# Linear transformer: the order of ScalarE's work within a step, with the third feed-forward part ahead of the attention's copy

### What does this kernel compute?

```python
for i in range(DEPTH):                       # 6 layers, 8 heads of 16
    xn = _layernorm(x, ln1_w[i], ln1_b[i])
    q, k, v = heads(xn @ wq[i]), heads(xn @ wk[i]), heads(xn @ wv[i])
    q = softmax(q, axis=-1)                  # over the features of a head
    k = softmax(k, axis=-2)                  # over the tokens
    context = einsum('bhnd,bhne->bhde', k, v)
    attn = einsum('bhnd,bhde->bhne', q, context)
    x = attn @ wo[i] + bo[i] + x
    xn = _layernorm(x, ln2_w[i], ln2_b[i])
    hdn = xn @ w1[i]                         # 512 features
    hdn = where(hdn >= 0, hdn, 0.01 * hdn)
    x = hdn @ w2[i] + x
```

### What does the change do?

Two entries of ScalarE's list for a step change places. The copy of the turned queries (chunk `one`) comes ahead of the exponential of the queries (chunk `now`), where it came behind it. The two terms of the third feed-forward part (`raw(two, 2)`) come ahead of the copy of the attention's result, where they came behind it. No instruction is added or taken away, and the other engines' lists are as they were.

```diff
--- before.py
+++ after.py
@@ -3099,11 +3099,10 @@
                     features(hT1[:], now.attn(5 * P, 2), s_turn1, s_hT1, now)
                 if one.exists:
                     turned(T_BANK, k_tok[:], s_k_turn, s_k_tok, one)
-                if now.exists:
-                    exponential(q, s_q_less, s_q_exp, now)
                 if one.exists:
                     turned(T_BANK, qT[:], s_q_turn, s_qT, one)
                 if now.exists:
+                    exponential(q, s_q_less, s_q_exp, now)
                     exponential(k, s_k_less, s_k_exp, now)
                 if two.exists:
                     features(hT2[:], two.ffn(8 * P, 2), s_turn2, s_hT2, two)
@@ -3111,10 +3110,11 @@
                     raw(two, 1)
                 if now.exists:
                     values_out(now, one)
+                if two.exists:
+                    raw(two, 2)
                 if one.exists:
                     turned(C_BANK, aT[:], s_a, s_aT, one)
                 if two.exists:
-                    raw(two, 2)
                     raw(two, 3)
 
             steps(act, step, all_in(act))
```

### What does the profiler show before the change?

The page is one execution under the profiler, slowest core; times in us unless marked ns, Lnnn a source line. Parts: engine busy times, 40 slices in busy tenths (PEclk is TensorE's granted clock), DMA queues, the critical chain, the costliest instruction groups (busy, mean ns, idle before and its releaser), DMA issues. The chain is left out here.

```text
span 4222.4 us, 119937 instructions
## 1 busy us (share of the span) xinstructions
PE 3513.2 (83%) x44673; PEld 2457.0 (58%) x44674; DVE 2745.8 (65%) x6958; ACT 2380.1 (56%) x5931; POOL 2473.4 (59%) x2841
## 2 busy tenths in 40 slices
PE   8999959999999659698594899987679999787766
PEld 5666646666666547455363666664356666453444
DVE  6888856666666523476443788875778888663655
ACT  6777735555555334286121777764567777553633
POOL 6666656666666553475424666655456666755733
PEclk9999979999999879898697999998689999887968
DMA  2111010000000122101121111101011101000023
GB/s 69 37 32 37 27 66 5 7 10 10 5 7 2 48 64 75 51 18 43 53 74 52 47 32 37 37 22 48 2 38 32 37 32 37 2 2 6 2 82 94
DMA packets 90537, 145.81 MB, mean 35 GB/s; under 512 B 10112, under 2 KB 66816, under 8 KB 89664
## 3 DMA queue, kind: packets, MB, share of 16 engines
q1 hardware_dynamic: 79936, 119.72, 8.8%
q0 software_dynamic: 10240, 20.99, 1.6%
HBM read 109.61 MB, written 31.06 MB: 33 GB/s over the span
## 5 line engine op out<-in xcount | busy, mean ns | idle before, releaser
L2202 POOL TENSOR_TENSOR t_cross_E<-t_cross_E,t_cross_inverse 128x1028 f32<-128x1028 f32 x128 | 243.1, 1899 | 164.7 <-DVE t_cross_inverse L2475 164.7
L2202 POOL TENSOR_TENSOR e_cross_E<-e_cross_E,e_cross_inverse 128x1028 f32<-128x1028 f32 x128 | 243.1, 1900 | 160.7 <-DVE e_cross_inverse L2475 160.7
L2202 POOL TENSOR_TENSOR a_cross_E<-a_cross_E,a_cross_inverse 128x1028 f32<-128x1028 f32 x128 | 243.1, 1900 | 156.9 <-DVE a_cross_inverse L2475 156.9
L3011 PE MATMUL l_psum<-l_ffn_w,l_hidden 128*128 128x128 f32 x1536 | 218.1, 285 | 32.2 <-POOL l_hidden L2884 32.1
L3011 PEld LDWEIGHTS l_psum<-l_ffn_w,l_hidden 128*128 128x128 f32 x1536 | 190.7, 192 | 70.5 <-POOL l_hidden L2884 43.6
L3004 PE MATMUL l_psum<-l_hT,l_ffn_w 128*128 128x512 f32 x384 | 204.4, 635 | 0.9 <-ACT l_hT L3068 0.9
L2463 DVE TENSOR_REDUCE t_cross_negtop<-t_cross_psum 128x2 f32<-128x514 f32 x256 | 165.4, 688 | 49.5 <-PE t_cross_psum L2277 48.0
L2463 DVE TENSOR_REDUCE e_cross_negtop<-e_cross_psum 128x2 f32<-128x514 f32 x256 | 165.2, 687 | 43.3 <-PE e_cross_psum L2272 40.9
L2463 DVE TENSOR_REDUCE a_cross_negtop<-a_cross_psum 128x2 f32<-128x514 f32 x256 | 165.1, 687 | 40.6 <-PE a_cross_psum L2272 38.5
L2884 POOL TENSOR_TENSOR l_hidden<-l_hidden,l_less 128x512 f32<-128x512 f32 x96 | 122.0, 1293 | 94.0 <-ACT l_hidden L3092 94.0
L3165 DVE TENSOR_TENSOR inner<-l_psum,inner 128x512 f32<-128x512 f32 x48 | 33.2, 691 | 212.1 <-PE l_psum L2996 212.1
(11 more groups left out here) (755 smaller groups left out, 11750.3 us busy)
## 6 DMA issues: line engine op xcount, KB each, us to landing
a_cross_context<-context SPq DMA_DIRECT2D x32, 546.0 KB, 3.5
e_cross_context<-context SPq DMA_DIRECT2D x32, 546.0 KB, 3.5
t_cross_context<-context SPq DMA_DIRECT2D x32, 546.0 KB, 3.5
u_moe_weights<-pack_u_moe SPq DMA_DIRECT2D x1, 5633.0 KB
slots<-l_blank SPq DMA_DIRECT2D x6, 832.0 KB, 12.1
a_moe_x_slots<-slots SPq DMA_DIRECT2D x26, 192.0 KB
slots<-a_moe_y_slots SPq DMA_DIRECT2D x26, 192.0 KB
c_moe_x_slots<-slots SPq DMA_DIRECT2D x26, 192.0 KB
```

What stands on the lines that cost most here:

```text
L2202: pool.tensor_tensor(E[:, n % N], E[:, n % N], spread(inverse[:, n % 4], SK, 2), ALU.mult).then_inc(s_unit, 1)
L3011: last = pe.matmul(psum[:, D_BANK, t * P:(t + 1) * P], hidden[:, f, t * P:(t + 1) * P], c.ffn((NF + f) * P), start=(f == 0 and t == 0), st ...
```

### How fast was the old version?

| | |
|---|---|
| time, median of 3 runs | 4225.03 us (4223.93 to 4225.69) |
| profiled execution, time | 4224.2 us |
| profiled execution, span | 4222.4 us |
| linear transformer in the span | about 565 to 1440 us |
| busy from 565 to 1440 us | PE 797.75, VectorE 537.51, ScalarE 464.35, GpSimd 554.64 us |
| granted clock of PE there | 0.98 of full speed |

### What was predicted before the run?

The prediction took PE (TensorE) to set the pace in the linear transformer, at 17.52 us a step. Savings of 30 us from the down projections' wait and 1 us from the queries' copy led to 4194 us, range 4184 to 4203 us.

### Did it help?

The kernel needs nearly the same time, 0.35% less.

The kernel after takes 4212.25 us (median of 15 runs, 4206.56 to 4219.56), the kernel before 4226.53 us in its 15 runs. The ratio is 0.9965 with a 95% interval of 0.9958 to 0.9972, so 14.8 us are saved (11.8 to 17.8 us), about half of the forecast. Inside the linear transformer the traces show the same without the scatter of the rest: from the first addition of the attention's result to the last (48 of them, by their starts in the timeline) the kernel before takes 825.29 us (594.71 to 1420.00) and the kernel after 810.38 us (597.48 to 1407.86), 14.9 us less.

The account below looks back on a forecast made before the run.

Parts of the forecast that it names:

- TensorE waits for the third part, and ScalarE's order is why.: In the linear transformer, PE loses about 0.67 us a step before down projections, because ScalarE reaches third-part terms late.
- The third part's terms fit into ScalarE's idle time.: On ScalarE, the two terms take about 1.1 us, fit the 1.91 us idle and don't delay the attention's copy.
- The copy of the turned queries is worth next to nothing.: Before the second transposes, moving ScalarE's copy ahead of the exponential saves 0 to 6 us, counted as 1 us.
- Nearly all of the 32.1 us that TensorE waited ahead of the down projections come back, "say 30 us".: At the second-half down projections, GpSimd finishes the third part about 1.8 us earlier, returning about 30 of 32.1 us.

### Why the forecast had the direction right and twice the size

The main cause: the reorder on ScalarE took away a wait of TensorE worth 0.64 us a step, and the earlier work then ran into GpSimd's sum of the output bias, which held up VectorE's normalised tiles by 0.18 us in some steps and 0.37 us or more in others. The tiles lost 13.7 us in all, on the path that sets the step, and the linear transformer became 14.9 us shorter. With GpSimd's sum moved into an idle stretch as well, the tiles were back at the 1.11 us of before, and the linear transformer was 29.9 us shorter than before the change (4197.8 us for the kernel, in 4 runs); some 1.5 us of that lie in one step in which TensorE's granted clock fell in the other traces and stayed at full in this one.

- **TensorE waits for the third part, and ScalarE's order is why.** Right. TensorE's idle time ahead of the down projections went from 32.2 us to 2.1 us. This half of the change alone, with the queries' copy left in its place, gave the same times of most steps as both (17.07 and 17.25 us), and the kernel took 4217.2 us.
- **The third part's terms fit into ScalarE's idle time.** Right. The copy of the attention's result still waits 0.80 us for TensorE, where it waited 1.91 us.
- **The copy of the turned queries is worth next to nothing.** Right: 0 to 6 us, counted as 1 us, and alone it measured 4225.5 us against 4226.1 us. The normalised tiles and the keys' exponential were there as second waits.
- **Nearly all of the 32.1 us that TensorE waited ahead of the down projections come back, "say 30 us".** This step failed: 14.9 us came back. It carried the freed 0.64 us through to the end of the step with every duration as it was. But the engines did not shift together. TensorE's queries' projection and all that follows on VectorE moved 0.64 us earlier against the addition of the attention's result, while GpSimd's sum of the bias stayed 3.6 us behind that addition. In 44 of the 48 steps the normalised tiles had started at most 0.21 us behind the end of the sum, or up to 0.22 us before it at no loss; now they start 0.42 to 0.87 us before its end. In all 44 the first of the four tiles ends 0.08 to 0.09 us after the sum does, whether the sum is long or short, and the other three take as long as ever: it is a wait and not a general slowing. What the tiles lose, the step loses: in the last four layers it mostly takes 17.07 us with tiles of 1.29 us, 17.25 us with tiles of 1.48 us, and 16.88 us with tiles of 1.11 us once the sum is moved. The rows that tell of it, GpSimd's sum ending at 1020.25 us and the tiles starting at 1020.45 us, stood in the timeline of before, and the forecast did not ask what lay next to the work that it moved.

The late tiles are on the path for two reasons: TensorE's second transposes wait for them, and VectorE's work on the keys comes behind them, then ScalarE's keys' exponential, and only then the second features, for which the up projections wait. The loss shows at the first of these: TensorE waited 29.9 us for the tiles with the change, and 16.2 us once the sum was moved too, 13.7 us less. TensorE's wait for the second features, up from 0.9 us to 6.4 us, is not a sign of the collision: it is 6.4 us with the sum moved as well, and 6.7 us with the copy of the turned queries alone put ahead, where the tiles take 1.11 us.

The Trainium skill, page "SBUF — State Buffer", section "Who interferes with whom", says that VectorE and GpSimd share a pair of ports that one instruction holds alone, that a tensor_scalar of VectorE can need the pair, and that the one that comes second is held until the first is done. The traces agree in that a tile took up to 955 ns beside the sum and at most 349 ns without it, though overlaps of up to 0.22 us cost nothing here. The runs show the hold; that the ports are its cause is the Trainium skill's account, and no run here tests it apart. By the same section an instruction of VectorE with one input from SBUF, outside the modes that use the pair, doesn't contend; that agrees too, as the batch statistics took 0.87 us with 0.76 us of the sum beside them and 0.88 us with 0.16 us of another sum.

### What carries over to other kernels?

When a wait is taken off one engine, list what its followers will newly overlap with on the engines that do not move along, above all where VectorE and GpSimd each work from SBUF, and look for instructions that now miss each other by a fraction of a microsecond. If a gain comes out at half its size, look for lines whose maximum has grown while the median has not, and see which instruction of another engine ends just ahead of them. An order that costs nothing before a change (the sum of the bias behind the second moments) can be the new limit after it, and the remedy can be as small as one move in a list.

### What did the runs show of the hardware?

A four-tile tensor_scalar on VectorE that overlapped with a GpSimd tensor_tensor by 0.4 us lost 0.18 us, by 0.6 us 0.37 us, and by 0.87 us 0.61 us, while overlaps of up to 0.22 us in the kernel before cost nothing that shows: the group ended no sooner than 0.85 us after GpSimd did in any step. GpSimd's sum itself took 1.09 us in every second layer and 1.27 us in the others, which made the collision dearer there; why it differs was not tried.
